# Macaron layer on one core: the first gate computed from x itself, the first norm moved beside the routing

### What is the reference?

```python
x = L0_attn_x
x = x + 0.5 * _L0_ffn_ref(_layernorm(x, axis=-1), Wg, W1, b1, W2, b2)
x = x + _L0_attn_ref(_layernorm(x, axis=-1), mask, Wq, bq, Wk, bk, Wv, bv, Wo, bo)
x = x + 0.5 * _L0_ffn_ref(_layernorm(x, axis=-1), Wg, W1, b1, W2, b2)

def _L0_ffn_ref(x, Wg, W1, b1, W2, b2):      # 8 experts, the best 2 of each token
    gate_logits = jnp.einsum('bsd,de->bse', x, Wg)
    top_w, top_i = jax.lax.top_k(gate_logits, TOP_K)
    top_w = jax.nn.softmax(top_w, axis=-1)
    w_per_expert = jnp.einsum('bske,bsk->bse', jax.nn.one_hot(top_i, NUM_EXPERTS), top_w)
    for i in range(NUM_EXPERTS):
        h = jax.nn.gelu(jnp.einsum('bsd,df->bsf', x, W1[i]) + b1[i])     # 128 -> 512
        results = results + w_per_expert[..., i:i+1] * (jnp.einsum('bsf,fd->bsd', h, W2[i]) + b2[i])

def _L0_attn_ref(x, ...):                     # linear attention, 16 heads of 8, phi = elu + 1
    numer = einsum(q, cumsum(k v)); denom = einsum(q, cumsum(k))
    return (numer / (denom + EPS)) @ Wo.T + bo
```

### Which lines change?

`kernel()` also hands over x transposed (`x_T`, 128 x 2048), x in tiles (`x_tiles`, rows of 2 KB in each transfer) and `b2_blk` already laid out, for 32 rows of `w_all` at a time. The gate takes its logits from raw x: the weights are `wg_mid` = (1 - 1/D) * wg, made on PE (center times wg) and copied by ScalarE; a ninth column of 1/D gives the mean. The norm's factor 1/std is positive and the same for all experts of a token, so that the ranks are those of the normalised x; the gap of the two logits is multiplied with `rstd` afterwards. ScalarE sums the squared deviations (16 Squares with `accum_out`) while VectorE ranks; VectorE makes `rstd` behind `lo_f`; ScalarE then normalises tiles 0 to 9, GpSimd tiles 10 to 15. `HOTS` gets 22 blocks and `ACT_HOTS` 10, in both passes, and the third block of VectorE moves ahead of `past`. The fold runs on PE behind the counts, its copy on ScalarE behind the one-hot blocks.

```diff
+    WARM_GATE = (4, 5)
+    ACT_NORMS = 10
-    HOTS = ((0, 8), (8, 14), (14, 18))
-    ACT_HOTS = ((18, 25), (25, 32))
+    HOTS = ((0, 8), (8, 15), (15, 22))
+    ACT_HOTS = ((22, 27), (27, 32))
 SP
+            sp.dma_start(wg[:, :], Wg).then_inc(wg_in, 16)
             for c in range(NC):
-                sp.dma_start(x[:, c * CH:(c + 1) * CH, :], x_v[:, c * CH:(c + 1) * CH, :]).then_inc(x_in[c], 16)
-            sp.dma_start(wg[:, :], Wg).then_inc(wg_in, 16)
+                sp.dma_start(xnT[:, c * CH * P:(c + 1) * CH * P], xT_d[:, c * CH * P:(c + 1) * CH * P]).then_inc(xT_in[c], 16)
+            for c in range(NC):
+                sp.dma_start(x[:, c * CH:(c + 1) * CH, :], x_d[:, c * CH:(c + 1) * CH, :]).then_inc(x_in[c], 16)
+            sp.dma_start(w_attn[:, :], Wa).then_inc(attn_in, 16)
+            sp.dma_start(bias[:, :], ba).then_inc(attn_in, 16)
             sp.dma_start(w2[:, :]...).then_inc(w2_in, 16)
...
-            for t in range(NT):
-                sp.dma_start(b2_rep[t * E:(t + 1) * E, :], b2).then_inc(b2_in, 16)
+            sp.dma_start(b2_blk[:, :], b2).then_inc(b2_in, 16)
 GpSimd: center, wg_mid's ninth column and eps first, ident and per_feature later, tile_mask gone
-            pool.wait_ge(b2_in, 16 * NT)
-            g.tensor_tensor(b2_blk[:, :, :], b2_rep[...], tile_mask[...], ALU.mult).then_inc(b2_blk_ready, 1)
+            pool.wait_ge(rstd_ready, 1)
+            for t in range(ACT_NORMS, NT):
+                pool.wait_ge(x_in[t // CH], 16)
+                g.tensor_scalar(xn[:, t, :], x[:, t, :], neg_mean[:, t:t + 1], rstd[:, t:t + 1],
+                                ALU.add, ALU.mult).then_inc(xn_pool, 1)
 ScalarE
-                    for half in range(2):
...
+                    act.wait_ge(center_ready, 1)
+                    s.activation(warm[:, f, 2:3], eps[:, 0:1], ACT.Sqrt)
+                    act.wait_ge(fold_ps, 1)
+                    s.copy(wg_mid[:, 0:E], banks[:, 1, 0:E]).then_inc(mid_sb, 1)
+                    for t in range(NT):
...
+                        s.activation(diag[:, t, :], x[:, t, :], ACT.Square, bias=neg_mean[:, t:t + 1],
+                                     accum_out=spread[:, t:t + 1]).then_inc(spread_ready, 1)
+                    act.wait_ge(spread_ready, NT)
+                    s.activation(std[:, :], spread[:, :], ACT.Sqrt, scale=1.0 / D, bias=eps[:, 0:1]).then_inc(std_ready, 1)
+                    act.wait_ge(rstd_ready, 1)
+                    for t in range(ACT_NORMS):
+                        s.activation(xn[:, t, :], x[:, t, :], ACT.Identity, bias=shift[:, t:t + 1],
+                                     scale=rstd[:, t:t + 1]).then_inc(xn_ready, 1)
                 act.wait_ge(lo_ready, f + 1)
...
+                if f == 0:
+                    act.wait_ge(fold_ps, 2)
+                    s.copy(w_fold[:, :], banks[:, 4, :]).then_inc(fold_sb, 1)
 VectorE (start_half is gone)
+                    if f == 0:
+                        v.tensor_scalar(neg_mean[:, a:b], raw[:, a:b, E], -1.0, None, ALU.mult).then_inc(mean_ready, 1)
...
                 v.tensor_copy(lo_f[:, :], lo_i[:, :]).then_inc(lo_ready, 1)
+                if f == 0:
+                    dve.wait_ge(std_ready, 1)
+                    link(v.reciprocal(rstd[:, :], std[:, :]))
+                    v.tensor_tensor(shift[:, :], neg_mean[:, :], rstd[:, :], ALU.mult).then_inc(rstd_ready, 1)
...
                 hot(1)
+                hot(2)
                 item(v.tensor_tensor(past[:, :, :], ...))
-                hot(2)
...
-                    v.tensor_tensor(gap[:, :], gap[:, :], rstd_3[:, :], ALU.mult).then_inc(gap_ready, 1)
+                v.tensor_tensor(gap[:, :], gap[:, :], (rstd, rstd_3)[f][:, :], ALU.mult).then_inc(gap_ready, 1)
 PE
-            pe.wait_ge(consts, 14)
+            keep_warm(WARM_GATE[0])
...
+                mm(banks[:, 1, 0:E], center[:, :], wg[:, :], start=True, stop=True).then_inc(fold_ps, 1)
+                keep_warm(WARM_GATE[1])
+                pe.wait_ge(mid_sb, 2)
+                logits(0)
+                logits(1)
...
+                if f == 0:
+                    fold()
                 keep_warm(WARM_COUNTS)
...
-                    mm(mix_bank(c), w_allT[:, :], b2_blk[:, c * CH:(c + 1) * CH, :]...)
+                    rows = slice(c * CH * E, (c + 1) * CH * E)
+                    mm(mix_bank(c), w_allT[rows, :], b2_blk[rows, :], start=True, stop=False, skip_group_check=True)
```

More of the change, by code:

```diff
@@ L109, in macaron_kernel @@
         xgT = rows_sb
+        neg_mean = sb("neg_mean", [P, NT])
+        spread = sb("spread", [P, NT])
         stats = sb("stats", [P, NT, 6])
@@ L228, in macaron_kernel @@
         dve_step = sem("dve_step")
-        var_ready, std_ready, shift_ready = sem("var_ready"), sem("std_ready"), sem("shift_ready")
+        spread_ready, std_ready, shift_ready = sem("spread_ready"), sem("std_ready"), sem("shift_ready")
+        xT_in = [sem(f"xT_in{c}") for c in range(NC)]
+        mean_ready, rstd_ready, mid_sb = sem("mean_ready"), sem("rstd_ready"), sem("mid_sb")
+        xn_pool = sem("xn_pool")
         xn_ready, xn_stored = sem("xn_ready"), sem("xn_stored")
@@ L269, in logit_bank @@
             bank, first = (((6, 0), (0, 0)), ((3, H * VE), (0, 0)))[f][k]
-            return banks[:, bank, first:first + NT * E]
+            return banks[:, bank, first:first + NT * (E + 1 - f)]
         def parts_done(f, k):
@@ L345, in _ @@
             g = nc.gpsimd
+            g.memset(center[:, :], -1.0 / D).then_inc(const_step, 1)
+            g.memset(wg_mid[:, E:E + 1], 1.0 / D).then_inc(mid_sb, 1)
+            g.memset(eps[:, :], LN_EPS).then_inc(const_step, 1)
+            pool.wait_ge(const_step, 2)
+            g.affine_select(out=center[:, :], in_=center[:, :], compare_op=ALU.not_equal, fill=1.0 - 1.0 / D, base=0,
+                            pattern=[[-1, P]], channel_multiplier=1).then_inc(center_ready, 1)
             g.memset(ident[:, :], 0.0).then_inc(const_step, 1)
@@ L385, in _ @@
             g.memset(quarter[:, :], 0.25).then_inc(const_step, 1)
[L386 to L390, removed]
+            pool.wait_ge(const_step, 13)
             g.memset(vx[:, :, :, :], 1.0).then_inc(consts, 1)
             g.memset(state[:, :], 0.0).then_inc(consts, 1)
[L393 to L395 removed]
+            pool.wait_ge(rstd_ready, 1)
[3 more added lines that the diff above has]
+                                ALU.add, ALU.mult).then_inc(xn_pool, 1)
             def ffn_moves(f):
@@ L896, in _ @@
             v.memset(blank[:, :], 0.0).then_inc(blank_ready, 1)
-            def start_half(half):
-                a, b = half * NT // 2, (half + 1) * NT // 2
-                for t in range(a, b):
-                    if t % CH == 0:
-                        dve.wait_ge(x_in[t // CH], 16)
-                    v.bn_stats(stats[:, t, :], x[:, t, :]).then_inc(dve_step, 1)
-                steps[0] += b - a
-                dve.wait_ge(dve_step, steps[0])
-                variance(a, b, var_ready)
-                dve.wait_ge(std_ready, half + 1)
-                link(v.reciprocal(rstd[:, a:b], std[:, a:b]))
-                for t in range(a, b):
-                    v.tensor_scalar(xn[:, t, :], x[:, t, :], mean[:, t:t + 1], rstd[:, t:t + 1],
-                                    ALU.subtract, ALU.mult).then_inc(xn_ready, 1)
-            start_half(0)
-            start_half(1)
             gate_and_route(0)
@@ new lines, in logits @@
+                def logits(k):
+                    a, b = PARTS[0][k]
+                    for t in range(a, b):
+                        if t % CH == 0:
+                            pe.wait_ge(xT_in[t // CH], 16)
+                        last = mm(logit_bank(0, k)[:, t * (E + 1):(t + 1) * (E + 1)], xnT[:, t * P:(t + 1) * P],
+                                  wg_mid[:, :], start=True, stop=True)
+                    last.then_inc(logits_ps, 1)
+                pe.wait_ge(center_ready, 1)
+                pe.wait_ge(wg_in, 16)
@@ new lines, in gate, with fold @@
+                mm(banks[:, 1, 0:E], center[:, :], wg[:, :], start=True, stop=True).then_inc(fold_ps, 1)
[3 more added lines that the diff above has]
+                logits(1)
+                pe.wait_ge(consts, 14)
+            def fold():
+                pe.wait_ge(attn_in, 16 * 2)
+                mm(banks[:, 4, 0:QD], per_feature[:, :], bias[:, 0:QD], start=True, stop=False)
+                mm(banks[:, 4, 0:QD], center[:, :], w_attn[:, 0:QD], start=False, stop=True)
+                mm(banks[:, 4, QD:], tri[0:1, :], bias[:, QD:], start=True, stop=True).then_inc(fold_ps, 1)
@@ L1261 @@
     inputs['W1b'] = _np.concatenate([W1, b1.reshape(E, DF // P, P).transpose(0, 2, 1)], axis=2)
+    x, b2 = _np.asarray(inputs['L0_attn_x']), _np.asarray(inputs['L0_ffn_b2'])
+    NT, CH = x.shape[1] // P, P // (4 * E)
+    inputs['x_tiles'] = x[0].reshape(NT, P, D).transpose(1, 0, 2)
+    inputs['x_T'] = x[0].T
+    inputs['b2_blk'] = _np.zeros((4 * CH, E, CH, D), b2.dtype)
```

(3 more changed lines are left out.)

112 lines of the change are left out of this document (35 added, 77 removed).

### What did one profiled run look like?

The page is one execution under the profiler, slowest core; times in us unless marked ns, Lnnn a source line. Parts: engine busy times, 40 slices in busy tenths (PEclk is TensorE's granted clock), DMA queues, the critical chain, the costliest instruction groups (busy, mean ns, idle before and its releaser), DMA issues.

```text
span 374.8 us, 7884 instructions
## 1 busy us (share of the span) xinstructions
PE 307.9 (82%) x2048; PEld 256.2 (68%) x2048; DVE 217.6 (58%) x601; ACT 147.3 (39%) x451; POOL 192.4 (51%) x243
## 2 busy tenths in 40 slices
PE   1987889877679986698999996767799577979965
PEld 1943679876679975466677775435699576979845
DVE  5899335433234542779999999994354333336413
ACT  2217346534234340234444552563365343244200
POOL 6041744666665550366677775217346666645520
PEclk9997799989989999699999999569899989899996
DMA  7531646454446416000000000216465544454156
GB/s 223 152 109 30 210 132 179 125 159 127 135 120 180 126 39 209 22 0 2 1 2 1 0 3 29 84 30 192 116 177 156 144 134 132 132 150 143 37 139 217
DMA packets 24629, 40.27 MB, mean 107 GB/s; under 512 B 4113, under 2 KB 8337, under 8 KB 24594
## 3 DMA queue, kind: packets, MB, share of 16 engines
q1 hardware_dynamic: 20498, 31.43, 29.1%
q0 software_dynamic: 4096, 8.40, 7.1%
HBM read 32.48 MB, written 7.34 MB: 106 GB/s over the span
## 4 chain that ended last, share of the span: by engine, by line
PE 45%; DVE 14%; another core or an unknown queue 13%; ACT 9%; issue 8%; DMA 7%; POOL 3%; DVEq 1%; SPq 0%; POOLq 0%; ACTq 0%
PE banks L1074 13%; PE banks L1083 12%; PE banks L1197 4%; ACT h_act L543 3%; DMA y_back<-y_rows 3%; DVE prod L925 3%; DVE local L929 3%; PE banks L1092 2%; DMA y_back<-xn_rows,src_row 2%; PE banks L1173 2%; PE banks L1137 2%; PE banks L995 2%; DVE beats L687 2%; POOL kv L436 1%
## 5 line engine op out<-in xcount | busy, mean ns | idle before, releaser
L405 POOL DMA_INDIRECT y_back<-xn_rows,src_row x64 | 61.8, 965 | 72.8 <-PE banks L1092 20.7
L828 DVE TENSOR_TENSOR h_pre<-banks,w1b 128x512 f32<-128x512 f32 x78 | 53.5, 689 | 70.2 <-PE banks L1074 43.3
L1074 PE MATMUL banks<-rows_sb,w1b 128*128 x624 | 89.1, 288 | 1.0 <-ACT rows_sb L535 0.5
L1083 PE MATMUL banks<-w,h_act 128*128 x624 | 85.5, 282 | 1.7 <-ACT h_act L543 1.6
L1074 PEld LDWEIGHTS banks<-rows_sb,w1b 128*128 128x128 f32 x624 | 80.4, 201 | 3.4 <-issue 1.6
L413 POOL DMA_INDIRECT y_rows<-y_back,pair_row x64 | 62.8, 981 | 38.6 <-DVE y_back L840 24.3
L1083 PEld LDWEIGHTS banks<-w,h_act 128*128 128x128 f32 x624 | 79.0, 199 | 2.2 <-issue 2.2
L543 ACT ACTIVATE h_act<-h_pre 128x512 f32<-128x512 f32 x78 | 48.7, 624 | 22.2 <-DVE h_pre L828 17.9
L840 DVE SCALAR_TENSOR_TENSOR y_back<-banks,own_item,y_back 128x128 f32 x78 | 27.4, 351 | 49.0 <-PE banks L1083 27.0
L535 ACT COPY rows_sb<-banks 128x128 f32<-128x128 f32 x64 | 16.9, 263 | 82.7 <-remote 52.8
L436 POOL TENSOR_TENSOR kv<-qk,vx 128x1024 f32<-128x1024 f32 x16 | 31.5, 1969 | 18.1 <-DVE qk L865 18.1
(11 more groups left out here) (203 smaller groups left out, 440.7 us busy)
## 6 DMA issues: line engine op xcount, KB each, us to landing
w1b<-in_W1b SPq DMA_DIRECT2D x78, 258.0 KB
y_back<-y_rows SPq DMA_DIRECT2D x16, 256.0 KB, 5.3
xn_rows<-rows_sb SPq DMA_DIRECT2D x8, 256.0 KB, 2.4
x<-in_L_attn_x SPq DMA_DIRECT2D x4, 256.0 KB, 3.4
y_back<-xn_rows,src_row POOLq DMA_INDIRECT x64
y_rows<-y_back,pair_row POOLq DMA_INDIRECT x64
out<-x SPq DMA_DIRECT2D x4, 256.0 KB, 2.3
w_attn<-in_W_attn SPq DMA_DIRECT2D x1, 256.0 KB
```

Of the source, the lines that this page charges most:

```text
L405: g.indirect_dma_start(out=xg[:, n, :], out_offset=None, in_=xn_rows[f][:, :], in_offset=bass.IndirectOffsetOnAxis(ap=src_row[:, n:n + 1], ...
L828: v.tensor_tensor(h_pre[:, r, :].rearrange("p (c n) -> p c n", c=FC), h_bank(r).rearrange("p (c n) -> p c n", c=FC), w1b[:, q, DF:DF + FC] ...
L1074: last = mm(h_bank(r)[:, c * P:(c + 1) * P], w1b[:, q, c * P:(c + 1) * P], xgT[:, bass.ds(at[i][0], P)], start=True, stop=True)
L1083: last = mm(y_bank(r), h_act[:, r, c * P:(c + 1) * P], w2[:, bass.ds(col + c * P, P)], start=(c == 0), stop=(c == FC - 1))
```

### How long did it take before?

| what | us |
|---|---|
| three timed runs, median (lowest to highest) | 375.79 (372.77 to 379.87) |
| the profiled execution, its own time | 376.57 |
| its span, first to last instruction | 374.8 |

### Did it help?

The edit saved 2.2% of the run time.

| | before | after |
|---|---|---|
| median of ten timed runs each, us (lowest to highest) | 375.74 (372.77 to 379.87) | 367.45 (363.21 to 368.62) |
| profiled execution, us (span) | 376.57 (374.8) | 367.49 (365.7) |
| mean granted TensorE clock | 0.921 | 0.908 |

The ratio is 0.978, 95% interval 0.9735 to 0.9827: 2.2% faster, 8.3 us between the medians, where 5.9 were forecast.

What follows compares the result with a forecast made beforehand. One chain of waits up to the first gather was taken as the bound. First pass 6.35 us earlier, second 0.45 later: net 5.9, so 376.57 becomes 370.7 profiled, 369.9 against the median; range 364.0 to 374.5.

Steps and rivals of the forecast that it cites:

- the rival with the raised clock: Zero products ahead of the gate raise PE's clock: `lo_f` at 16.3, gain 7.6, time 368.2; chance 0.25.
- Part 1: The gate, up to `lo_f`: logits from raw x at 8.9 and 12.2, `lo_f` at 17.95 instead of 27.42, gain 9.45.
- the forecast's own branch: The gate's products run at the lower clock, as in the old gate: logits at 8.9 and 12.2, `lo_f` at 17.95.
- What bounds it: Up to the first gather, one chain of waits; some 3.5 us of it a block by GpSimd's b2 product, not work.
- Part 2, Squares: ScalarE's 16 Squares beside the ranking: 0.5 each (bounds 0.31 and 0.62), root done at 17.6, just ahead of `lo_f`.
- Part 2, ScalarE's blocks: ScalarE's last first-pass one-hot block, behind ten normalisations of 3.95: ready at `lo_f` + 9.05, where it was + 6.4.
- Part 2, GpSimd's six: GpSimd's six normalisations beside VectorE's one-hot blocks: 0.35 each, all in VectorE's way, 2.1; `src_row` at 29.0.
- The prediction's own sign of being wrong: Among the signs named for being wrong: GpSimd's six normalisations take over 1 us each.
- The rival of the late stores: VectorE's blocks hold up GpSimd's normalisations, 1.6 each: done at 28.0, stored by 31.5, gain 3.4, time 372.4; chance 0.06.
- Part 3: The second pass shares the new block split: its `src_row` comes 0.45 later, leaving a net gain of 5.9.
- A gain ahead of `src_row` should reach the end whole: Gather, expert items and all that follows hang on `src_row`, so time won ahead of it is won at the end.
- The pause of 4.84 us: All engines' pause after the first items moves: gone 365.1, doubled 374.7; chance 0.09 that it goes or shrinks, 0.05 grows.

Runs made afterwards that it cites:

- e1: Kernel after without the zero products ahead of the gate (WARM_GATE 0, 0); ratio to the kernel before 0.984.
- e6: Kernel after with the old shares of one-hot blocks (VectorE 18, ScalarE 14) in the second pass only; ratio to the kernel before 0.985.
- e7: Kernel after with all 16 normalisations on ScalarE, none on GpSimd; ratio to the kernel before 0.983.
- e2: Kernel before with only b2_blk handed over laid out, GpSimd's b2 product gone; ratio to the kernel before 1.0085.
- e8: Kernel after with GpSimd's six normalisations started only behind VectorE's first-pass one-hot blocks; ratio to the kernel before 0.985.
- e3: Kernel before with b2_blk laid out and the fold moved behind the first pass's counts; ratio to the kernel before 0.998.

### Why was the prediction right in its direction and low in size?

The time, 367.45, lies in the range; the forecast of 369.9 was 2.5 us too slow, the rival with the raised clock (368.2) nearer. The table stood at 25.93 instead of 28.95, 3.0 sooner: 2.5 of it is the gate, 0.35 the block that GpSimd did not cost, 0.33 the steps from ScalarE's last block to the table (1.27, forecast 1.6), less 0.16 for ScalarE's blocks. By its own steps:

- *Part 1.* The gate at the lower clock missed for this trace: "I take the same: logits at 8.9 and 12.2" became 9.2 for all 32, and so `lo_f` (by its end) 15.45 instead of 17.95. The gate also began 0.75 earlier (4.95). The argument against the rival (the old gate's products never raised it) fell, as the old gate had no zero products: e1 is that case, at 332 ns. In e6 and e7, with the zero products, the forecast's own branch came true, `lo_f` at 17.9 by its end. Both belong to this kernel, and which one the profile of after caught is luck.
- *What bounds it.* "Some 3.5 us of the path are a block, not work" was half the truth: the fold lay behind the block on PE, and alone its removal wins 0.3 (e2). As the change moves the fold too, the sum did not suffer, but by luck: the prediction does not name this second wait.
- *Part 2, Squares.* 0.385 apart, between the bounds of 0.31 and 0.62, where 0.5 was taken. The root came at 15.54, 0.1 behind `lo_f`: a near tie at another place than forecast, since x's landing at 8.9 starts the Squares. In e8, where x came later, VectorE did wait 1.09.
- *Part 2, ScalarE's blocks.* Right: `lo_f` + 9.2, forecast 9.05; ten normalisations 3.95 as forecast.
- *Part 2, GpSimd's six.* Mis-sized and the wrong way round: 0.35 each, 2.1 taken from VectorE, became 1.24 each and 0.45. The prediction's own sign of being wrong, over 1 us each, came true. The rival of the late stores had the mechanism: GpSimd done at 23.6 and stored at 26.1, level with the table, instead of 28.0 and 31.5, as it began at 16.1 instead of 18.4 and took 1.24 each instead of 1.6. By the Trainium skill (SBUF — State Buffer, "Who interferes with whom") a VectorE instruction with two SBUF inputs and a GpSimd one that reads SBUF shut each other out for a whole instruction. e8 against after shows both directions, with these numbers, and the longest of the six in after, 2.45, agrees: it runs from 19.56 to 22.01, over two whole blocks of VectorE (19.51 to 20.72 and 20.78 to 21.85).
- *Part 3.* 0.44 lost against the kernel before, 0.45 forecast; against the old shares in the same kernel (e6) it is 0.66.
- *"A gain ahead of `src_row` should reach the end whole".* For after it did in the profiled pair (9.35 there, 9.1 at the end; 8.3 between the medians). As a rule it fell: e3's 3.2 us did not reach the end, in its trace with the clock low behind the pause, which the forecast leaves as it is.
- *The pause of 4.84 us* (44.13 in the earlier trace rows), a rival by itself. In the kernel before not all engines stop that long: PE works until 47.66, and all stand idle together until 48.95. In after the piece is off the chain: VectorE still waits, for something that the core's rows do not show ("remote"), but PE works through. VectorE in the kernel before, then in after:

```profile
48.95 1.29 DVE L828 TENSOR_TENSOR h_pre<-banks,w1b 128x512 f32<-128x512 f32 x2 [6.38 <-remote]
...
41.20 0.69 DVE L847 TENSOR_TENSOR h_pre<-banks,w1b 128x512 f32<-128x512 f32 x1 [3.57 <-remote]
```

The 4.84 us that the rival priced were not won with it, as the stretch from the first gather to the second pass's took 215.25 instead of 215.60. Why the engines stop there stays open.

### What carries over to other kernels?

Before a wait is priced, look for the second one that ends with it on the engine behind: of b2's block and the fold either alone was worth 0.3 us at the table, both 3.2. Where two engines share one-hot and norm work, ask which one the other holds up, by timing one with the other out of the way. And a few microseconds won ahead of a long PE stage need not reach its end: in e2 and e3 some 3 us went where PE, not a gather, set the pace at the lower clock. So look at the granted clock right behind each idle stretch.

### What did the runs show of the hardware that was not expected?

- ScalarE's Square with a sum is two instructions, 0.39 and 0.19 long, but 0.385 apart, against 0.31 without a sum; those are of bf16 and these of f32, so the sum need not be the whole difference.
- The clock's row and the rate can differ at the start: in e1, e6 and e7 the granted clock reads 1.00 until the gate is over and beyond, while the weight loads take 332 and 333 ns; in after most take 192 and the row falls to 0.50 from 8 us on. There the duration of a load is what tells.
- Nine zero products ahead of the same gate raised the rate in five traces of seven.
- Four loads of 256 KB issued behind four others landed after 5.8 to 6.7 us, first in the queue after 2.9 to 3.9.
